# The order of work of a fused attention and ternary feed-forward kernel on eight cores

### What does this kernel compute?

```python
h = layernorm(x)
Q, K, V = h @ W_Q, h @ W_K, h @ W_V              # 24 heads of 64
K[tier 0, 1] += (h[..., higher tiers] @ Fk) @ Pk  # rank 8 per head
V[tier 0, 1] += (h[..., higher tiers] @ Fv) @ Pv
x = x + softmax(causal(Q @ K^T / 8)) @ V @ W_O
w = clip(round(W / (mean(abs(W)) + 1e-5)), -1, 1)
x = x + (layernorm(x) * gamma + beta) @ w^T + bias
```

### What does the change do?

It changes the list and what its events wait for. Blocks 0 and 1 come as one group of units, in which key units of the pairs 0 to 5 stand first; weights are issued in this order, the later ones when the third buffer of rows has been filled again. The first attention stage begins at unit `UPRE`, while value and query units of blocks 0 and 1 are still to come; a step waits in the list until the units it reads have been listed. In later blocks each query unit follows the key unit of its pair, and pairs go in the order 2 to 11, 0, 1. The transpose is an event of its own (LT), bound to `BEND`, the end of the last query or value unit of the block that the buffer held. Reciprocal (N2) and its product (N3) stand after the next two score steps. A ternary chunk comes in two halves (WH). The buffers `gbb` and `ccr` change places.

```diff
+PORD = list(range(2, NPAIR)) + [0, 1]
...
 UEND = {}
-for _b in range(NB):
-    if _b == 5:
+_HIGH = list(range(6, NPAIR))
+
+for _b in (0, 1):
+    _add("c1", _b, 0)
+    _add("c2", _b, 0)
+    for _pr in range(6):
+        _add("K", _b, _pr)
+for _pr in _HIGH:
+    _add("K", 0, _pr)
+    _add("K", 1, _pr)
+for _b in (0, 1):
+    for _t in range(4):
+        _add("V", _b, _t)
+    _add("Q", 0, PORD[_b])
+UPRE = len(UNITS)
+for _i in range(4):
+    _add("V", 0, 4 + _i)
+    if _i % 2 == 1:
+        _add("Q", 0, PORD[2 + _i // 2])
...
+UEND[0] = UEND[1] = len(UNITS)
+for _b in range(2, NB):
+    if _b == 4:
         _add("T", 0, 0)
     _add("c1", _b, 0)
     _add("c2", _b, 0)
-    for _pr in range(NPAIR):
+    for _pr in PORD:
         _add("K", _b, _pr)
+        if _b % 2 == 0:
+            _add("Q", _b, _pr)
     for _g in range(3):
         for _t in range(4):
             _add("V", _b, 4 * _g + _t)
-    if _b % 2 == 0:
-        for _pr in range(NPAIR):
-            _add("Q", _b, _pr)
     UEND[_b] = len(UNITS)
+
+BEND = [max(UOF[_k] for _k in UOF if _k[0] in ("Q", "V") and _k[1] == _b) + 1 for _b in range(NB)]
...
 def build_timeline():
...
+    def rows_out():
+        while rows and (rows[0] < 8 or ("D", BEND[rows[0] // 4 - 2] - 1) in seen):
+            put(("LT", rows.pop(0)))
...
+    def kvload():
+        while pos["l"] < len(ITEMS):
+            j, pr, jj, g0, g1 = ITEMS[pos["l"]]
+            if pos["l"] >= NKV and ("P", ITEMS[pos["l"] - NKV][4]) not in seen:
+                return
...
-    for u in range(0, UEND[1]):
+    for u in range(0, UPRE):
         unit(u, 0, len(unit_mms(u)))
...
         for g in range(g0, g1):
-            ev.append(("S", g))
+            kvload()
+            while ("L", STEPS[g]["it"]) not in seen:
+                mm = unit_mms(u)
+                unit(u, m, len(mm))
+                done += sum(mm[m:])
+                u, m = u + 1, 0
+                kvload()
+            put(("S", g))
+            if norm:
+                put(norm.pop(0))
             if g >= 2:
-                ev.append(("P", g - 2))
+                put(("P", g - 2))
+                if STEPS[g - 2]["plast"]:
+                    norm.append(("N2", g - 2))
+                    norm.append(("N3", g - 2))
+                kvload()
...
+    emit_stage(first[0], first[1], UPRE, UEND[3])
+    emit_stage(first[1], first[2], UEND[3], UEND[5])
+    emit_stage(first[2], first[3], UEND[5], UEND[7])
+    put(("BR",))
+    put(("BX", 0))
+    put(("CC", 2))
+    put(("BC",))
     for s in range(1, 4):
...
-    emit_stage(first[3], first[4], UEND[7], UEND[8], {})
+        put(("BX", s))
+    emit_stage(first[3], first[4], UEND[7], UEND[8], hold=6)
...
-    gbb = at("gbb_sb", [128, 3 * D], F32, R_M)
-    ccr = [at(f"ccr{i}", [128, NPAIR * 128], BF16, R_M + 24576 + 3072 * i) for i in range(3)]
+    gbb = at("gbb_sb", [128, 3 * D], F32, R_M + 9216)
+    ccr = [at(f"ccr{i}", [128, NPAIR * 128], BF16, R_M + 3072 * i) for i in range(3)]
...
                     if b >= 2:
-                        sp.wait_ge(pe_un, UEND[b - 2])
+                        sp.wait_ge(pe_un, BEND[b - 2])
...
             g.wait_ge(d_x[1], 16)
-            for i, (a, b) in enumerate([(0, 6), (6, 8), (8, 10), (10, 12)]):
-                g.dma_start(wk[:, WOFF[a]:WOFF[b]], wk_d[:, WOFF[a]:WOFF[b]]).then_inc(d_wk[i], 16)
-            g.wait_ge(d_wk[0], 16)
-            for i, (a, b) in enumerate([(0, VOFF[1]), (VOFF[1], VOFF[2]), (VOFF[2], WTOT)]):
-                g.dma_start(wv[:, a:b], wv_d[:, a:b]).then_inc(d_wv[i], 16)
+            g.dma_start(wk[:, 0:WOFF[6]], wk_d[:, 0:WOFF[6]]).then_inc(d_wk[0], 16)
+            g.wait_ge(d_x[0], 16 * 3)
+            for i, (a, b) in enumerate([(6, 8), (8, 10), (10, 12)]):
+                g.dma_start(wk[:, WOFF[a]:WOFF[b]], wk_d[:, WOFF[a]:WOFF[b]]).then_inc(d_wk[i + 1], 16)
+            g.dma_start(wv[:, 0:VOFF[1]], wv_d[:, 0:VOFF[1]]).then_inc(d_wv[0], 16)
             for qn in range(2):
                 pr = UNITS[QUL[qn]][2]
                 g.dma_start(wqr[qn % 2][:, 0:128 * nfc(pr)],
                             wq_d[:, WOFF[pr]:WOFF[pr + 1]]).then_inc(d_wq[qn % 2], 16)
+            for i, (a, b) in enumerate([(VOFF[1], VOFF[2]), (VOFF[2], WTOT)]):
+                g.dma_start(wv[:, a:b], wv_d[:, a:b]).then_inc(d_wv[i + 1], 16)
...
+                elif e[0] == "N2":
+                    jp = STEPS[e[1]]["jp"]
                     v.wait_ge(v_dn, jp + 1)
                     v.reciprocal(rec[:], den[:]).then_inc(v_rc, 1)
+                elif e[0] == "N3":
```

More of the change, by code:

```diff
@@ L54 @@
 for _j in range(4):
-    for _pr in range(NPAIR):
+    for _pi, _pr in enumerate(PORD):
         for _jj in range(_j + 1):
@@ L64 @@
             for n, (ch, lo, dg) in enumerate(sub):
-                STEPS.append(dict(j=_j, pr=_pr, jp=_j * NPAIR + _pr, it=it, chunks=ch, lo=lo, diag=dg,
+                STEPS.append(dict(j=_j, pr=_pr, jp=_j * NPAIR + _pi, it=it, chunks=ch, lo=lo, diag=dg,
                                   pfirst=(_jj == 0 and n == 0), plast=(_jj == _j and n == len(sub) - 1),
@@ L86 @@
 UEND = {}
-for _b in range(NB):
-    if _b == 5:
+_HIGH = list(range(6, NPAIR))
[16 more added lines that the diff above has]
+        _add("Q", 0, PORD[2 + _i // 2])
+for _i in range(4):
+    _add("V", 1, 4 + _i)
+    if _i % 2 == 1:
+        _add("Q", 0, PORD[4 + _i // 2])
+for _i in range(4):
+    _add("V", 0, 8 + _i)
+    if _i % 2 == 1:
+        _add("Q", 0, PORD[6 + _i // 2])
+for _i in range(4):
+    _add("Q", 0, PORD[8 + _i])
+    if _i % 2 == 1:
+        _add("V", 1, 8 + _i // 2)
+for _t in (2, 3):
+    _add("V", 1, 8 + _t)
+UEND[0] = UEND[1] = len(UNITS)
+for _b in range(2, NB):
+    if _b == 4:
         _add("T", 0, 0)
@@ L150 @@
         STN[_i] = len(STN)
+VGN = {}
+for _u in UNITS:
+    if _u[0] == "V" and _u[2] % 4 == 0:
+        VGN[(_u[1], _u[2] // 4)] = len(VGN)
 QUN = {}
@@ L155, with spread @@
 QUL = sorted(QUN, key=lambda i: QUN[i])
[L158 to L163, removed]
+def spread(b, lns, others):
+    out = []
+    for i, L in enumerate(lns):
+        out.append(("LN", L))
+        out += others[len(others) * i // 4:len(others) * (i + 1) // 4]
+    return out
+EXTRA = {0: [("LN", L) for L in range(4, 8)]}
+EXTRA[1] = spread(1, range(8, 12), [])
+EXTRA[2] = spread(2, range(12, 16), [("WA", c) for c in range(0, 8)])
+EXTRA[3] = spread(3, range(16, 20), [("WA", c) for c in range(8, 16)])
+EXTRA[4] = spread(4, range(20, 24), [("WQ", c) for c in range(0, 5)])
+EXTRA[5] = spread(5, range(24, 28), [("WQ", c) for c in range(5, 10)])
+EXTRA[6] = spread(6, range(28, 32), [("WQ", c) for c in range(10, 16)])
+EXTRA[7] = []
 XI = [("LN", L) for L in range(4)]
@@ L179, with put, slot_free, beside @@
 LXTOT = list(_cnt)
+XI_LX = sorted(LXN, key=lambda e: LXN[e])
 def build_timeline():
     ev = []
-    nextx = [0]
-    def xload():
[L187 to L196, removed]
+    seen = set()
+    pos = dict(x=0, l=0)
+    waiting = []
+    rows = []
+    norm = []
+    def put(e):
+        ev.append(e)
+        seen.add(e)
+    def xload():
+        if pos["x"] < len(XI):
+            put(("X", pos["x"]))
+            pos["x"] += 1
+    def rows_out():
+        while rows and (rows[0] < 8 or ("D", BEND[rows[0] // 4 - 2] - 1) in seen):
+            put(("LT", rows.pop(0)))
+    def slot_free(e):
+        n = LXN[e]
+        old = XI_LX[n - 2] if n >= 2 else None
+        return old is None or old[0] != "LN" or ("LT", old[1]) in seen
+    def beside():
+        rows_out()
+        while waiting:
+            e = waiting[0]
+            if e[0] == "LA" and not slot_free(("LN", e[1])):
+                return
+            if e[0] == "WH" and not slot_free(("WQ", e[1])):
+                return
+            put(waiting.pop(0))
+            if e[0] == "LA":
+                rows.append(e[1])
+                rows_out()
+            if e[0] in ("LA", "WA") or (e[0] == "WH" and e[2] == 1):
+                xload()
+    def kvload():
+        while pos["l"] < len(ITEMS):
+            j, pr, jj, g0, g1 = ITEMS[pos["l"]]
+            if pos["l"] >= NKV and ("P", ITEMS[pos["l"] - NKV][4]) not in seen:
+                return
+            jp = STEPS[g0]["jp"]
+            if jj == 0 and jp >= 3 and ("S", PLAST[jp - 3]) not in seen:
+                return
+            if jj == j:
+                need = [UOF[("K", b, pr)] for b in (2 * j, 2 * j + 1)]
+                need += [UOF[("V", b, 4 * (vslot(pr) // 4) + 3)] for b in (2 * j, 2 * j + 1)]
+                if any(("D", u) not in seen for u in need):
+                    return
+            if jj == 0 and ("D", UOF[("Q", 2 * j, pr)]) not in seen:
+                return
+            put(("L", pos["l"]))
+            pos["l"] += 1
@@ L198, in build_timeline @@
     after = {}
     for b in range(8):
-        u0 = UEND[b - 1] if b else 0
-        n = UEND[b] - u0
+        u0, u1 = {0: (0, 8), 1: (UPRE, UEND[1])}.get(b, (UEND[b - 1] if b else 0, UEND[b]))
+        n = u1 - u0
         ex = EXTRA[b]
```

(121 more changed lines are left out.)

2 lines of the change are left out of this document (removed).

### What does the profiler show before the change?

How to read it: one execution, slowest core, us unless ns; L and a number is a source line. 1 busy time by engine, 2 the same in 40 slices (tenths; PEclk the granted TensorE clock), 3 DMA queues, 4 the chain that set the end, 5 groups by cost and what they waited for, 6 DMA issues and landing times.

```text
span 2252.3 us, 27962 instructions; the slowest of 8 cores (2225.6 to 2252.3 us)
## 1 busy us (share of the span) xinstructions
PE 1806.9 (80%) x8658; PEld 677.8 (30%) x8658; DVE 927.5 (41%) x1224; ACT 1048.5 (47%) x1249; POOL 289.6 (13%) x367
## 2 busy tenths in 40 slices
PE   0295878767989687678888797948899989989987
PEld 0142333322433222223223232322233323333333
DVE  1231416527564327554455222205444443443363
ACT  0010023313456444356676575846677666766400
POOL 2011101111110111100001110001111111111131
PEclk9997989879999898889899898979999999999999
DMA  9855536555575557445445474553244333333232
GB/s 193 163 143 108 136 127 165 202 103 146 161 214 167 154 116 195 134 142 152 144 141 145 106 134 114 161 199 92 77 132 134 117 102 101 117 108 96 71 89 75
DMA packets 185483, 302.84 MB, mean 134 GB/s; under 512 B 111488, under 2 KB 119040, under 8 KB 173696
## 3 DMA queue, kind: packets, MB, share of 16 engines
q1 hardware_dynamic: 156912, 206.21, 32.3%
q0 software_dynamic: 28432, 94.85, 16.7%
HBM read 243.79 MB, written 63.44 MB: 136 GB/s over the span
## 4 chain that ended last, share of the span: by engine, by line
PE 61%; DVE 14%; DMA 12%; issue 5%; ACT 4%; SPq 3%; POOL 1%; DVEq 0%; ACTq 0%; POOLq 0%
PE oA L746 9%; PE sps L724 9%; PE fb L703 9%; PE fb L659 7%; PE oB L748 6%; DMA wqr<-wq 5%; PE fb L676 5%; PE fb L701 4%; PE fb L665 4%; DVE st L865 2%; PE fb L679 2%; SPq L469 2%; DVE rec L847 2%; PE fb L670 2%; DMA d_w<-wq 2%
## 5 line engine op out<-in xcount | busy, mean ns | idle before, releaser
L776 ACT ACTIVATE psb<-sps,cshift 128x1024 bf16<-128x1024 f32 x720 | 798.7, 1114 | 475.4 <-PE sps L726 470.0
L746 PE MATMUL oA<-psb,vrg 128*128 128x512 bf16 x960 | 346.4, 369 | 94.5 <-DVE psb L836 46.5
L724 PE MATMUL sps<-qrg,krg 64*128 64x512 bf16 x960 | 335.0, 366 | 45.6 <-ACT psb L776 22.8
L748 PE MATMUL oB<-psb,vrg 128*128 128x512 bf16 x960 | 339.4, 361 | 0.0
L726 PE MATMUL sps<-qrg,krg 64*128 64x512 bf16 x960 | 335.5, 366 | 0.0
L659 PE MATMUL fb<-lnxT,wk_sb 128*128 128x512 bf16 x1056 | 284.2, 398 | 38.9 <-DVE kst L931 30.2
L703 PE MATMUL fb<-w_sb,xnT 128*128 128x512 fp8e4 x1024 | 267.3, 388 | 5.4 <-DVE x L936 4.3
L665 PE MATMUL fb<-lnxT,wqr 128*128 128x512 bf16 x528 | 160.4, 440 | 117.0 <-DMA wqr<-wq 116.3
L836 DVE TENSOR_TENSOR psb<-psb,mk_sb 128x256 bf16<-128x256 bf16 x192 | 63.0, 332 | 409.1 <-ACT psb L776 299.7
L724 PEld LDWEIGHTS sps<-qrg,krg 64*128 64x128 bf16 x960 | 82.4, 93 | 414.8 <-issue 414.6
L931 DVE CAST kst<-fb 128x512 bf16<-128x512 f32 x144 | 98.4, 686 | 235.5 <-PE fb L665 118.7
(11 more groups left out here) (80 smaller groups left out, 1629.9 us busy)
## 6 DMA issues: line engine op xcount, KB each, us to landing
vrg<-d_v SPq DMA_DIRECT2D x120, 384.0 KB, 5.6
xt<-xp SPq DMA_DIRECT2D x32, 1024.0 KB, 7.1
xt<-wft SPq DMA_DIRECT2D x32, 1024.0 KB, 6.0
krg<-d_k SPq DMA_DIRECT2D x120, 256.0 KB, 4.9
d_v<-vst POOLq DMA_DIRECT2D x24, 768.0 KB, 4.4
x<-xp SPq DMA_DIRECT2D x16, 1024.0 KB, 8.1
out_own<-x POOLq DMA_DIRECT2D x64, 256.0 KB, 2.8
d_k<-kst POOLq DMA_DIRECT2D x96, 128.0 KB, 3.7
```

The source lines that it names most:

```text
L724: t.matmul(ps[:, n * k:n * (k + 1)], krg[r][0:64, 128 * c:128 * (c + 1)], qs[0:64, lo:512], start=True, stop=True, tile_position=(0, 0))
L746: t.matmul(oA[:, lo:512], vrg[r][:, 192 * c:192 * c + 128], psb[gs % NPS][:, n * k:n * (k + 1)], start=st["pfirst"], stop=fin)
L748: last = t.matmul(oB[:, lo:512], vrg[r][:, 192 * c + 64:192 * c + 192], psb[gs % NPS][:, 512 + n * k:512 + n * (k + 1)], start=st["pfirst" ...
L776: a.activation(psb[gs % NPS][:], sps[gs % 2][:], AF.Exp, bias=cshift[:], scale=0.125).then_inc(a_ex, 1)
```

### What were the times without the change?

| what | before |
|---|---|
| median of 3 runs | 2253.51 us (2247.27 to 2354.78) |
| profiled execution | 2253.91 us, span 2252.3 us |
| TensorE matmuls | 1806.9 us busy (80%), 8658 |
| ScalarE | 1048.5 us busy (47%) |
| VectorE | 927.5 us busy (41%) |
| GpSimd | 289.6 us busy (13%) |
| mean granted TensorE clock, this core | 0.920 |
| DMA | 302.84 MB, mean 134 GB/s |

### Did it help?

The edit saved 9.2% of the run time.

The changed kernel takes 2045.07 us in the median of 3 runs, against 2253.51 us; the ratio is 0.9083, with a 95% interval of 0.9026 to 0.9141. In some executions the cores of one die run at a lower clock and the time is longer (2118.09 us in one of these three); the ratios leave those out, the medians don't.

The account below looks back on a forecast made before the run. The prediction took TensorE to set the pace, busy 1807 of 2252 us, with its 445 us of idle to be won. Terms of 85, 25, 22 and 35 us, less 15 and 15, gave 137 net: 2115 us, range 2035 to 2205.

Parts of the forecast that it names:

- 137 us of gain: Whole kernel: terms summing to 167 us, less 15 for late third-block rows and 15 for returning waits.
- the start: First transposed rows: later-needed weights stand behind the rows, taking 35 us off TensorE's 93.5 us wait.
- query units between key units: Query weight loads: a key unit of up to 16 matmuls covers each, taking 85 us off 116.3.
- The reciprocal: Masks on VectorE: they no longer stand behind the 3.35 us reciprocal, taking 25 us off 46.5.
- The output stage: Its attention rows come ahead of the region's release, with six attention steps to cover them: 22 us off 31.1.
- The costs: Two deductions: 15 us for third-block rows transposed late, and 15 us for removed waits returning as the next one.
- the rows of the third block, transposed late: Third block: rows transposed after the first block's last query and value units, close before use, costing 15 us.
- waits that come back under another name: TensorE's waits: part of a wait that is removed returns as the next one, say 15 us.
- The clock: TensorE: granted clock 0.99 where it worked without gaps, mean 0.92, so denser work should not cost clock.
- The rival: DMA queues, 0.99 busy at the start, over half after, stay the limit: 2245 us; no chance of its own given.

### Why was the forecast right in direction and low in size?

The forecast was 2115 us, from 137 us of gain; the gain was 208. In the profiled executions the span fell by 211 us: TensorE's idle by 163, and its busy time by 48 for the same matmuls, as the mean granted clock rose from 0.920 to 0.956. The 137 us were idle alone, so 26 us of idle were missing and all of the clock. That the idle came out so near is partly luck, since terms failed in both directions: the start gave 9 us where 35 were taken, and the work on VectorE's rows, which was in no term, gave 53. The time lies 10 us inside the low end of the range.

**The main cause was found: query units between key units.** The forecast held that a key unit of up to 16 matmuls covers each load of query weights, and took 85 us off 116.3; the wait fell by 90.3, to 26.0. With the query units alone put back behind the value units, the changed kernel lost 71 us and its waits for these weights rose from 26.0 to 86.7 us; the old kernel with this part alone gained 77 us. The loss lies in the stretches of the third to the eighth block, 76 us in the profiled execution, and not in the start or the output. This is the largest single cause that the runs show, a third of the 208 us.

**The row work on VectorE was left out of the sum, and is the second cause.** In the old kernel a ternary chunk waited on VectorE, in program order, for the store of the chunk before it; in one place in the sixth block 5.16 us, and with the chunk itself TensorE stood 9.00 us for masks that were listed behind it. With the row work alone put back, the changed kernel took 2098.15 us, 53 more, in one execution. With a second buffer for the chunk as well, and the work as bunched as before, it took 2073.63 us, so about half of the 53 is the wait for the store. That the other half is the pieces of some 5.6 us, which urgent work stands behind, is likely but was not separated from the order of the rows and the rest that went back with them. The wait could be read ahead: 24.8 us on VectorE, in seven waits of the trace before. The forecast has no term for the row work. The Trainium skill, in "TensorE: Matmul & The Clock Gate", section "Architectural detail: the array is 16× 32×32, not 1× 128×128", calls VectorE's queue a strict FIFO, and this trace agrees: nothing that was listed behind the chunk ran in those 5.16 us, and masks whose input was written at 910.60 us ran at 917.89, when the chunk was done.

**The reciprocal was right in size and wrong in mechanism.** The forecast took 25 us off the mask waits, because masks no longer stand behind the 3.35 us reciprocal. With reciprocal and product put back the kernel lost 20 us, but the two mask waits did not move at all (24.1 and 6.3 us with and without); the waits for evictions of projection units rose from 21.5 to 38.7 us, and most of them (25.6 us) have a reciprocal in them or just ahead. The masks' own 61.2 us (46.5 and 14.7) fell to 30.4 with the spread row work; with the row work put back, and the reciprocal left late, they were 54.8.

**The start was the term that failed.** The forecast took 35 us off the 93.5 us that TensorE waited for the first rows, because later weights now stand behind the rows. The first block did start 44.1 us earlier, at 49.4 us, but the second block's rows then came at 124.1, a new wait of 50.3 us: the weights were still moving (DMA was full from 56 to 115 us too), and one load of rows sat in SyncE's queue for 37.71 us. With attention begun only behind the first two blocks, so that these hold the same work as before, they ended 9.4 us earlier than in the old kernel (311.6 against 321.0 us). The forecast named the limit itself, that the same bytes still have to land, and allowed too little for it. The Trainium skill, in "DMA: Bandwidth & Descriptors", section "Issuing engines are not separate DMA queues", says that transfers started by different engines run on the same 16 DMA engines; the trace agrees: SyncE starts the rows and GpSimd the weights, and the DMA share was 0.93 in the first 56 us after the change and 0.99 before.

**Attention begun early adds nothing.** With attention begun only when all units of the first two blocks are listed, and the rest of the change kept, the time was 2042.24 us. No term of the sum stood for it, rightly.

**The output stage.** The forecast took 22 us off a wait of 31.1 us; the wait is gone from the trace, and the stage is 24.8 us shorter. That part wasn't undone in a run.

**The costs were overdrawn, but for the start.** For the rows of the third block, transposed late, the forecast set 15 us: the wait was 4.9 us on the slowest core and at most 12.3 on the others. Another 15 us stood for waits that come back under another name. In the start that was far too little, with the 50.3 us above; behind it, the wait that grew most, for ScalarE's exponentials, went from 22.8 to 29.2 us.

**The clock was taken as unchanged, and gave 48 us.** The forecast said only that denser work should not cost clock. The busy time of the same 8658 matmuls fell from 1806.9 to 1758.8 us. In the stretches where idle went away the granted clock rose most, from 0.91 to 0.99 ahead of the output stage. The runs that put a part back show the same from the other side: with the reciprocal put back idle rose by 17 us and the busy time by 11, with the row work by 42 and 13. So a wait that is removed here is worth more than its length. The Trainium skill, in "TensorE: Matmul & The Clock Gate", section "Part 1: The HAM clock gate (the "warmup" mystery)", says that a hardware block sets this clock by how busy the engine has been, and lists two levels, and in a note a third, 13/16, for a die with several busy cores; the records of all cores in the profiled executions here have the first two only.

**The rival fell.** The strongest way to be wrong was that DMA stays the limit and waits only change name, at 2245 us. It holds for the head alone (0.65 of the DMA engines' time there, before and after); in the next stretch DMA moved 210 GB/s, where it had moved 151, and in the one after 173, where it had moved 158. The forecast had DMA over half busy all the way behind the start; in the output it was a third (0.33).

Query units 71 us, row work 53, reciprocal 20, output stage 25 and head 9 make 178 us of the 208, the clock's share within each. Two of these overlap: with the reciprocal put back the output stage alone was 9.2 us longer. So 30 to 40 us are open: the parts were undone one at a time, and what two of them share, or what the pair order gives, wasn't tried. One piece of it can be named. In the eighth block of the old kernel VectorE stood 13.67 us for a store of keys, which took 28.37 us beside the loads of the output weights, and TensorE 13.2 us for the sums listed behind it. The old kernel with the query units alone moved still has this wait (14.1 us); in the changed kernel the longest of its kind is 2.2 us. Which part removed it was not tried.

### What carries over to other kernels?

Place a unit with a long private load between units whose operands are resident, so that the load has a unit's time to land, and check it by moving that unit alone. Before trusting a wait's named releaser, look at what that engine did just before: the masks here were late because background work on the same engine waited for a store, and spreading that work in short pieces, each with its wait only where it is needed, was worth 53 us with what went along with it, against 71 for the loads. Where the first stretch is full of transfers, a better order gives the first unit an early start and the next one the wait.

### What did the runs show of the hardware that was not expected?

A plain load can hold its issuing queue for tens of microseconds: SyncE's issue of one load of rows took 37.71 us in the start after the change, and 0.52 us later in the same start. And the clock rose with the loss of idle that was scattered over long stretches: the kernel's idle fell by 37% (445.4 to 282.4 us) and its time at half speed by half (some 360 to some 180 us).
